# Output products placed later in TensorE's order, and inverse softmax sums passed through DRAM in 8 KB rows

### Which function is being tuned?

```python
sim = einsum('bhij', l2norm(q), l2norm(k)) * 8 + bias      # 16 heads, 256 queries, 257 keys
attn = softmax(where(causal, -big, sim))
out = einsum('bhij,bjd->bhid', attn, v)                    # 64 wide per head
y = layernorm(out.reshape(b, n, 1024) @ Wout, g_out)       # the "output product"
x2 = y + second_attention(rms(y))                          # 16 heads of width 8
return x + x2 + experts(rms(x2))
```

### What does the change do?

In TensorE's order, each output product but the third stands later: for the first, behind the two last score chunks and a value product of its batch; for the second, behind the same of the last batch; for the fourth, behind a projection and a round of the second attention. The transposes after the fourth and the product that reads them move too, and the order of VectorE and ScalarE is changed to suit. The inverse sums take another row order, four stores of 4 rows each put only the 16 rows that matter into DRAM, in the order of the head pairs, and two transfers, each of one 8 KB run to 64 partitions, take the place of four transfers in runs of 1 KB.

```diff
@@ -124,7 +124,7 @@
 
 
         table_d = nc.dram_tensor("bias_table", (H, TW), F32, kind="Internal").ap()
-        zinv_d = nc.dram_tensor("softmax_inverse_sums", (B, P, S), F32, kind="Internal").ap()
+        zinv_d = nc.dram_tensor("softmax_inverse_sums", (B, 2, 2, 4, S), F32, kind="Internal").ap()
 
 
         x = sb("x", [P, B * T, D])
@@ -277,11 +277,10 @@
         block = ctx.enter_context(nc.Block())
 
 
-        def spread_from(dram, b, g, e):
-
-
-            src = dram[b]
-            return bass.AP(tensor=src.tensor, offset=src.offset + (2 * g + e) * S, ap=[[0, DH], [32 * S, 4], [1, S]])
+        def spread_from(dram, b, e):
+
+            src = dram[b, e]
+            return bass.AP(tensor=src.tensor, offset=src.offset, ap=[[0, DH], [1, M * S]])
 
         def tiles(a, b):
 
@@ -338,13 +337,13 @@
             for b in range(B):
 
                 sp.wait_ge(s["zinv_ready"], b + 1)
-                sp.dma_start(zinv_d[b], zin[:]).then_inc(s["zinv_stored"], 16)
-                sp.wait_ge(s["zinv_stored"], 16 * (b + 1))
+                for r in range(4):
+                    sp.dma_start(zinv_d[b, :, :, r].rearrange("e g s -> (e g) s"), zin[32 * r:32 * r + 4, :]).then_inc(s["zinv_stored"], 16)
+                sp.wait_ge(s["zinv_stored"], 64 * (b + 1))
                 if b:
                     sp.wait_ge(s["on_ready"], b)
-                for g in range(2):
-                    for e in range(2):
-                        sp.dma_start(spread[DH * e:DH * (e + 1), 4 * g:4 * g + 4], spread_from(zinv_d, b, g, e)).then_inc(s["zinv_spread"], 16)
+                for e in range(2):
+                    sp.dma_start(spread[DH * e:DH * (e + 1)].rearrange("p m i -> p (m i)"), spread_from(zinv_d, b, e)).then_inc(s["zinv_spread"], 16)
             with sp.Fori(0, B) as b:
 
                 sp.wait_ge(s["res_part"], T * E * (b + 1))
@@ -417,7 +416,7 @@
             query_roots(7)
 
             def normalised(b):
-                pool.wait_ge(s["zinv_spread"], 64 * (b + 1))
+                pool.wait_ge(s["zinv_spread"], 32 * (b + 1))
                 pool.wait_ge(s["o_evac"], 2 * (b + 1))
                 for m in range(M):
                     last = pool.tensor_tensor(ob[b % 2][:, m], ob[b % 2][:, m], spread[:, m], ALU.mult)
@@ -646,12 +645,14 @@
                 chunk2(b, 1, 0)
                 if b < B - 1:
                     head_roots(b + 1)
-                if b:
+                if b > 1:
                     turned(b - 1)
                 chunk2(b, 1, 1)
                 chunk2(b, 2, 0)
                 chunk2(b, 2, 1)
                 evacuate2(b, 0)
+                if b == 1:
+                    turned(0)
                 evacuate2(b, 1)
 
 
@@ -937,7 +938,7 @@
                 v.tensor_scalar(zmx[:], zb[:, 0:S], 1e-37, None, ALU.max).then_inc(s["zmax_done"], 1)
                 dve.wait_ge(s["zmax_done"], b + 1)
                 if b:
-                    dve.wait_ge(s["zinv_stored"], 16 * b)
+                    dve.wait_ge(s["zinv_stored"], 64 * b)
                 v.reciprocal(zin[:], zmx[:]).then_inc(s["zinv_ready"], 1)
 
             def stats_y(b):
@@ -992,9 +993,9 @@
             inverse_sums(2)
             weigh(3, 3)
             head_norms(0)
-            stats_y(1)
             weigh(3, 4)
             weigh(3, 5)
+            stats_y(1)
             scaled_y(1)
             x2_sums(1)
             queries2_out(0)
@@ -1119,15 +1120,15 @@
 
             x2_gain(2)
             weighted_outputs(0)
+            head_sums(2)
+            head_norms(2)
             stats_y(3)
-            head_sums(2)
             scaled_y(3)
             x2_sums(3)
-            head_norms(2)
-            add_attention(0)
+            x2_scaled(3)
             queries2_out(2)
             keys2_out(2)
-            x2_scaled(3)
+            add_attention(0)
 
             x2_gain(3)
             weighted_outputs(1)
@@ -1329,7 +1330,7 @@
                                 out, rhs = out[:, P:S], late[:, e, r]
                             else:
                                 out, rhs = out[:, P - 1:S:P], px[:, b % 2, e, 4 * g + r]
-                            last = mm(out, sum_rows[:, 2 * g + e], rhs, start=(g == 0 and e == 0 and part == 0),
+                            last = mm(out, sum_rows[:, 2 * e + g], rhs, start=(g == 0 and e == 0 and part == 0),
                                       stop=(g == 1 and e == 1 and part == 2), skip_group_check=True)
                 last.then_inc(s["z_done"], 1)
 
@@ -1393,12 +1394,12 @@
                 scores(b, 3)
                 if b:
                     sums(b - 1, 1)
+                scores(b, 4)
+                scores(b, 5)
+                values(b, 0)
                 if b == 2:
                     pe.wait_ge(s["px_exp"], b + 1)
                     out_product(0)
-                scores(b, 4)
-                scores(b, 5)
-                values(b, 0)
                 sums(b, 0)
                 values(b, 1)
                 extra_scores(b + 1)
@@ -1496,11 +1497,11 @@
             scores(3, 3)
             project2(0)
             sums(2, 1)
-            out_product(1)
             scores(3, 4)
             scores(3, 5)
             pe.wait_ge(s["pair_act"], PAIR["p", 0][2])
             values(3, 0)
+            out_product(1)
             sums(3, 0)
             turn_operand(0, 0)
             turn_operand(0, 1)
@@ -1523,16 +1524,15 @@
             round2(1, 0)
             turn_x2(2)
             turn_outputs(0)
-            pe.wait_ge(s["hT2_ready"], 3)
-            out_product(3)
             project2(2)
             round2(1, 1)
+            out_product(3)
+            round2(1, 2)
+            values2(1, 0)
             turn_back(0)
-            round2(1, 2)
-            out_product2(0)
-            values2(1, 0)
             turn_operand(2, 0)
             turn_operand(2, 1)
+            out_product2(0)
             values2(1, 1)
 
             round2(2, 0)
```

### What did one profiled run look like?

The page is one execution under the profiler, slowest core; times in us unless marked ns, Lnnn a source line. Parts: engine busy times, 40 slices in busy tenths (PEclk is TensorE's granted clock), DMA queues, the critical chain, the costliest instruction groups (busy, mean ns, idle before and its releaser), DMA issues.

```text
span 258.2 us, 4841 instructions
## 1 busy us (share of the span) xinstructions
PE 217.7 (84%) x1970; PEld 151.2 (59%) x1970; DVE 146.5 (57%) x318; ACT 118.4 (46%) x174; POOL 85.3 (33%) x108
## 2 busy tenths in 40 slices
PE   0289798479999928997999877989998899999995
PEld 0154354343635318553766755857576689898885
DVE  1897779729086380459886075165464437327623
ACT  0305598677374610446323564184846751414230
POOL 3614949973000191069118019110030403004000
PEclk9999999999999995999999999999999999999999
DMA  6900055000002604300160430000000000000000
GB/s 193 426 13 0 0 135 198 4 1 0 3 4 49 136 20 93 69 3 3 38 147 0 103 84 3 0 3 3 0 4 3 0 0 3 20 0 24 8 12 20
DMA packets 10069, 11.77 MB, mean 46 GB/s; under 512 B 928, under 2 KB 9648, under 8 KB 9792
## 3 DMA queue, kind: packets, MB, share of 16 engines
q1 hardware_dynamic: 10048, 11.47, 16.0%
HBM read 10.38 MB, written 1.09 MB: 44 GB/s over the span
## 4 chain that ended last, share of the span: by engine, by line
PE 57%; DVE 13%; POOL 12%; ACT 7%; DMA 6%; issue 3%; SPq 1%; DVEq 0%; ACTq 0%; POOLq 0%
PE banks L1568 13%; PE banks L1340 7%; POOL on L423 6%; PE banks L1279 5%; PE banks L1312 5%; PE banks L1424 4%; PE banks L1207 3%; POOL o_raw L423 3%; DMA spread<-softmax_inverse_sums 3%; PE banks L1606 3%; PE banks L1620 3%; PE banks L1332 2%; ACT probs L629 2%; DMA rows<-in_rows 2%; PE banks L1428 2%
## 5 line engine op out<-in xcount | busy, mean ns | idle before, releaser
L929 DVE TENSOR_TENSOR probs<-probs,eb 128x1024 f32<-128x1024 f32 x24 | 29.8, 1279 | 18.2 <-ACT probs L588 18.2
L588 ACT ACTIVATE probs<-banks,key_shift 128x1024 f32<-128x1024 f32 x24 | 25.8, 1112 | 21.5 <-PE banks L1279 17.8
L629 ACT ACTIVATE probs<-banks,shift 128x1024 f32<-128x1024 f32 x24 | 25.7, 1113 | 9.2 <-PE banks L1428 9.2
L1279 PE MATMUL banks<-qt,kT 64*128 64x512 f32 x96 | 25.1, 630 | 2.5 <-ACT probs L588 2.1
L393 POOL TENSOR_TENSOR qin<-qss,minus_half 128x16 f32<-128x16 f32 x8 | 23.1, 2904 | 7.9 <-DVE qss L758 7.8
L1312 PE MATMUL banks<-probs,kvt 128*64 128x512 f32 (+1 forms) x128 | 23.3, 496 | 0.0
L423 POOL TENSOR_TENSOR o_raw<-o_raw,spread 128x256 f32<-128x256 f32 x16 | 14.1, 914 | 26.3 <-DMA spread<-softmax_inverse_sums 26.3
L1207 PE MATMUL banks<-wa,on 128*128 128x512 f32 x32 | 17.3, 668 | 1.2 <-DVE spread L764 1.2
L1568 PE MATMUL banks<-keys_space,wb 128*128 128x256 f32 x72 | 17.3, 382 | 0.0
L661 ACT ACTIVATE o_raw<-banks 128x512 f32<-128x512 f32 x12 | 7.2, 598 | 19.8 <-PE banks L1568 19.8
L1424 PE MATMUL banks<-qt 32*128 32x256 f32 (+1 forms) x256 | 13.9, 341 | 2.6 <-ACT probs L629 1.7
(11 more groups left out here) (212 smaller groups left out, 431.4 us busy)
## 6 DMA issues: line engine op xcount, KB each, us to landing
spread<-softmax_inverse_sums SPq DMA_DIRECT2D x16, 256.0 KB, 6.1
eb<-bias_table SPq DMA_DIRECT2D x4, 512.0 KB, 6.1
wb<-in_wb SPq DMA_DIRECT2D x1, 1842.0 KB, 10.3
wa<-in_wa SPq DMA_DIRECT2D x1, 1160.0 KB, 6.8
x<-in_x SPq DMA_DIRECT2D x1, 512.0 KB, 4.2
softmax_inverse_sums<-zin SPq DMA_DIRECT2D x4, 128.0 KB, 1.7
out<-x SPq DMA_DIRECT2D x4, 128.0 KB, 1.8
rows<-in_rows SPq DMA_DIRECT2D x1, 456.0 KB, 5.5
```

Of the source, the lines that this page charges most:

```text
L588: nc_.activation(pb[c], sc[:, 1024 * (c % 2):1024 * (c % 2 + 1)], ACT.Exp, bias=key_shift[:, b, k:k + 1]).then_inc(s["exp_done"], 1)
L629: nc_.activation(pb[2 * (0, 2, 1)[n] + i], pair_of(("s", b, n, i)), ACT.Exp, bias=shift2[:, 3:4]).then_inc(s["pair_act"], 1)
L929: v.tensor_tensor(p, p, w, ALU.mult).then_inc(s["mult_done"], 1)
L1279: last = mm(out.rearrange("p (m i) -> p m i", m=rhs.shape[1]), lhs, rhs, start=True, stop=True)
```

### How long did it take before?

| What | Value |
|---|---|
| median of 3 runs | 257.36 us |
| the profiled execution, its own time | 259.9 us |
| its span in the profile | 258.2 us |
| TensorE (PE) busy | 217.7 us, 84% |
| VectorE (DVE) busy | 146.5 us, 57% |
| ScalarE (ACT) busy | 118.4 us, 46% |
| GpSimd (POOL) busy | 85.3 us, 33% |
| chain that ended last, by engine | PE 57%, DVE 13%, POOL 12%, ACT 7%, DMA 6% |

### What did the forecast say?

The prediction took TensorE, waiting for the first output product, as the bound where the change acts. It summed 257.4 - 7.8 - 1.0 - 1.2 = 247.4 us, taken as 248.2 for VectorE's new order; range 245 to 252.

### What happened to the run time?

Change in run time: -4.1%.

The changed kernel takes 247.69 us (median of 4 runs, 247.0 to 247.96) against 258.1 us for the kernel before on the same chip (256.71 to 259.5): a ratio of 0.959, 95% interval 0.953 to 0.966, or 10.4 us. The profiled execution has a span of 245.3 us.

What follows compares the result with a forecast made beforehand.

Steps and rivals of the forecast that it cites:

- A wait of 6.15 us and a slow clock behind it, 7.8 us together: TensorE's first output product: running independent scores and values first removes 5.5 us of waiting and 2.5 of slow clock, about 7.8.
- The clock's part: First output product on TensorE: without a long gap before it, it should run at full clock, saving 2.5 us.
- Longer rows may help by 1 to 2 us, but GpSimd's results then arrive while TensorE still has work, so I count nothing: Transfers spreading the inverse sums: a possible 1 to 2 us from longer rows, counted as nothing because TensorE still has work.
- it had the product start near 97.5 us: First output product on TensorE: starts near 97.5 us, after scores and values fill 91.8 to about 97.1 us.
- The second product, 1.0 us: Second output product on TensorE, moved likewise: loses a wait of 1.4 us, of which 1.0 is counted.
- The fourth product, 1.2 us: Fourth output product and transposes behind it: waits of 1.65 and 1.06 us filled or hidden, 1.2 us counted.
- The 0.8 us that I set aside for VectorE's new order: VectorE's changed order: some loss allowed for, taking the forecast from 247.4 to 248.2 us.
- The rival, that rows of 8 KB might spread at half the rate and cost 7 us: Spreading transfers: 15 us for 7.43, first product starts at 105 us, kernel about 264 us; chance of slower 0.05.

### Why was the prediction right, and where it was off?

The main cause: TensorE's fixed order made it wait for the first output product while work that needed nothing from it stood behind. With the order alone changed the kernel took 249.8 us against 257.6; with the transfers alone 257.4; with both 247.7; and with everything changed but the first product put back, 254.5. The first product is thus worth 6.9 of the 10.4 us.

*A wait of 6.15 us and a slow clock behind it, 7.8 us together: right.* Between the first inversion of the sums and the last batch's extra scores the change saves 8.00 us, 7.80 of which come back when only that product is put back. The clock's part was forecast at 2.5 us and measured by itself: unread matmuls that fill 5.6 of the 6.15 us, with nothing moved, took the product from 6.29 to 3.81 us and the kernel from 258.3 to 256.0 us. The granted clock in that stretch was 1.00 then, and 0.51, the lower of the two levels (1.2 GHz), where only that product was put back and again followed an idle TensorE. The Trainium skill, "TensorE: Matmul & The Clock Gate", section "What's actually happening", says that a gate sets the matrix array's clock by how busy it has lately been, between 1.2 and 2.4 GHz; the trace agrees, with 0.51 and 1.00.

*"Longer rows may help by 1 to 2 us, but GpSimd's results then arrive while TensorE still has work, so I count nothing": this step failed.* It took GpSimd's 8.36 us as fixed. They are not: GpSimd's products run beside VectorE's, at about 0.72 us each alone and 1.70 beside them. Once TensorE goes on, VectorE has work through nearly the whole stretch, and with the order alone five of the eight products were slow, where three had been before, and the eight took 10.48 us; TensorE ran out of work and waited 2.77 us. The spread that arrives about 1.7 us earlier (11.25 us after the first inversion against 12.91 with the order alone) lets GpSimd start ahead of VectorE's products; four of its own are slow, and the eight take 9.46 us. They end at 95.28 us and TensorE's values at 95.34: the wait is gone, but only just. The forecast leaned on this without saying so: it had the product start near 97.5 us, ahead of the 97.8 us at which GpSimd ended in the kernel before. The transfers are thus worth about 2.1 us on top of the new order (249.8 to 247.7; 2.67 us in the traced stretch) and no measurable time under the old one (ratio 0.998, 0.995 to 1.001), where the same lead was partly eaten by GpSimd's longer products (9.51 us for 8.36). To that extent it was luck that the 7.8 us for the first product came out right: this term, counted as nothing, paid for a loss that I had not counted.

The Trainium skill, "GPSIMD Engine Reference", section "8. Key points", says that GpSimd shares its SBUF interfaces with VectorE and contends with VectorE instructions that have two SBUF inputs. VectorE's products here are of that kind, and 0.72 us becoming 1.70 beside them agrees with it, as does 0.73 us beside VectorE's reciprocal of the sums, which has one input. No run took VectorE's work away alone, so that the interface is the cause is argued, not shown.

*The second product, 1.0 us: right*, 0.92 by the trace; its wait of 1.39 us is gone.

*The fourth product, 1.2 us: too small*, 2.18 by the trace. I counted under half of two waits of 1.65 and 1.06 us, since other engines would set the pace. They did so only in part: both waits went, and one of 0.93 us for VectorE took the place of one of 0.20. That is 2.71 - 0.73 = 1.98 of the 2.18 us. No run moved this product, or changed VectorE's order, by itself, so the split is read from the traces alone. The 0.8 us that I set aside for VectorE's new order may be that longer wait.

The rival, that rows of 8 KB might spread at half the rate and cost 7 us, did not come about: from the first issue of the spread to GpSimd's start it took 7.19 us for 9.53.

### What carries over to other kernels?

On an engine with a fixed order, look for the longest wait and ask which instructions behind it need nothing from it: moving them ahead gives the wait back and here, on TensorE, also the clock that the product behind the wait had lost. Then time the released chain anew, since engines that used to stand idle beside it may now slow it: here a change of transfers that brought no measurable time became worth about 2 us once the order was right. To learn what a low clock costs by itself, fill the gap with matmuls that nobody reads, sized by a measured duration so that they end before the awaited data.

### What did the hardware show that was not expected?

- A 128x256 f32 product on GpSimd took 0.72 us alone and about 1.70 us beside VectorE's 128x1024 f32 products. VectorE paid too: three of its products spanned 3.43 us without GpSimd beside them, and with it 4.68 us in the changed kernel and 5.03 us with the order alone. In the latter the two engines went in step, each starting a product about every 1.67 us. Undisturbed, GpSimd started one every 0.68 us and VectorE one every 1.13, together 1.81, so side by side they came near to taking turns.
- In the executions that were profiled, a gap of 2.77 us left the next output product at 3.81 us; gaps of 5.31, 5.77 and 6.15 us made it 6.25, 6.46 and 6.29 us.
- Four stores of 4 KB and two spreads of 512 KB put GpSimd's start 11.05 us after the first inversion of the sums, one store of 128 KB and four spreads of 256 KB 13.05 us, both in the old order of the engines, though in the changed kernel the first spread was issued 0.54 us later after the inversion's end than in the kernel before (2.31 us against 1.77). Over all profiled kernels it was 11.05 to 11.59 us against 12.91 to 13.54.
